# Norm, routing and experts of three mixture layers put into one block each, and a load moved to an earlier stage

## The chip, the cores and the metric

The kernel runs on one core of a Trainium2 chip. Five engines have instruction streams of their own: TensorE (PE) for matrix products, VectorE (DVE) and ScalarE (ACT) for elementwise work, GpSimd (POOL), and SyncE (SP), which in this kernel issues every transfer. They meet by semaphores only. The metric is the device time in microseconds (us), as the median of several executions; one more execution is taken by the hardware profiler, and all rows below are from that one.

## What is computed

A decoder of four layers, each with a self attention, a cross attention and a feed-forward part, on 64 sequences of 64 tokens with 128 features, in float32. Each part is added to the residual after a layer norm. The feed-forward parts of layers 1, 2 and 3 are mixtures of experts; their gates are computed for all tokens and all experts are evaluated. Cut to what matters here:

```python
x = x + _L1_xattn_ref(_layernorm(x), ctx, ...)     # scores get a relative-position term from a table
# layer 1: 8 experts with a bottleneck of 64, the best 2 by logits
logits = xf @ w_gate
gates  = zeros.at[rows, top2_idx].set(softmax(top2_logits))
h = relu(einsum('td,edb->teb', xf, Wd) + bd);  y = 0.5 * (einsum('teb,ebd->ted', h, Wu) + bu)
out = einsum('te,ted->td', gates, y)
...
x = x + _L2_attn_ref(...)                           # a moving average: a kernel of 64 taps per feature, and attention
# layer 2: 8 experts of 256, the best 2 by softmax, weights normalised to sum 1
x1 = silu(einsum('td,efd->tef', xf, w1)); x3 = einsum('td,efd->tef', xf, w3)
out = sum over the 2 chosen of weight * einsum('tef,edf->ted', x1 * x3, w2)
# layer 3: 16 experts of 128 in 4 groups; best 2 groups, best 4 experts in them, and 2 shared experts
scores = sigmoid(logits); s = scores + bias        # a group's score is the sum of its two best s
tw = scores of the chosen 4, / their sum, * 2.5
y = einsum('etf,efd->etd', silu(h) * u, down_w); routed = einsum('etd,te->td', y, combine)
sh = silu(x @ sh_gate_w) * (x @ sh_up_w) @ sh_down_w
return routed + sh
```

## The kernel before

Features lie on the 128 partitions and the 4096 tokens on the columns. `k.x` is the residual and `k.h` the normed input, both kept in SBUF. Work goes by `G` = 8 groups of `GW` = 512 tokens, each of `TPG` = 4 tiles of 128. PSUM has eight banks of 512 columns. The program is a row of stages (`Stage`, `block()`); inside a stage each engine has its own list of instructions and its own loops, and a stage's instructions are issued on an engine in the order in which they are written.

`layer_norm` (line 141) goes through the eight groups: PE takes the mean (line 158), DVE subtracts it (214), ACT squares (181), PE takes the mean of the squares (163), ACT turns it into the reciprocal deviation by a logarithm (188) and an exponential (191), DVE scales (223). It can carry a second job, `side`: in layer 1's feed-forward this is `EmaKernel`, which makes the moving-average kernel on ACT and POOL and has SP store it as rows in DRAM.

`route` (996) is a stage of its own behind the norm. PE multiplies 32 tiles of 128 tokens by the router's weights, two matmul records for each tile (1043), into one bank. DVE then works on all 32 tiles at once, so on 256 elements a partition where there are 8 experts and 512 where there are 16: the largest logit, the exponential on ACT (1095), weights (1142 to 1171), rounds of choosing the best expert (1128 to 1138), and the shares of the chosen (1173 to 1180). Each of these operations waits for the one before it (`Chain.link`). For layer 3 a choice of the two best groups of experts comes before the rounds. PE transposes the weights (1061), ACT copies them out as gates, a row for each expert (1115), and SP stores the rows in DRAM (1070). In layer 3 `route` also computes the two shared experts on PE, ACT and POOL (1048 to 1055, 1081, 1087, 1101 to 1109).

`feed_forward` (842) is the next stage. An expert layer is cut into chunks of 128 hidden features: 4 chunks in layer 1, two experts to a chunk, 16 in layers 2 and 3. For each group and chunk PE makes first products (882, and 885 for the second factor), ACT applies the function (918), DVE multiplies by the second factor (962) and by the gate (969), PE accumulates the second product (891) in bank 6, and at the end of a group DVE adds that bank to the residual (977). PE issues the first products of chunk i+1 ahead of the second product of chunk i. A gate's row is loaded from DRAM, spread over the partitions, by SP (928) into a ring of four.

`l1_xattn` (1481) first computes the relative scores in a stage whose rows SP stores to DRAM (1514), and then runs `softmax_attention` (276), where SP reads them back (342) into a ring of two steps, `l1x_rel`; DVE adds them to the scores of a step (614), takes the largest (618) and subtracts it (620). `EmaKernel.load` issues the two halves of the Toeplitz array of the moving average, which layer 2's attention needs: 64 partitions each, 64 values for each feature, read as overlapping windows of the stored rows. All loads go through `Load` (257), which issues on SP when it is made, and whose `finish` makes every engine wait.

`l1_ffn`, `l2_ffn` and `l3_ffn` (1191 to 1221) call `layer_norm`, `route` and `feed_forward`; `l1_ffn` makes the Toeplitz load between its norm and its routing. `build` (2259) calls the twelve parts in order, and starts with the loads of x, the first weights, the context, the shared weights and layer 2's experts, issued one behind another. Layer 3's experts are loaded later into the place of layer 2's.

Of the kernel before, what the change touches and what calls it, by code (L numbers as in the profile page):

```python
# [21 lines left out]
D = 128  # L22
B, S = 64, 64
T = B * S
GW = 512
# [250 lines left out]
def softmax_attention(k, tag, q, sources, out_w=None, out_b=None, score_bias=None, rel=None, normed=False):  # L276
# [12 lines left out]
    with Stage(nc) as st:  # L289
# [18 lines left out]
        cf = st.sb(tag + "_context", [D, GW])  # L308
# [533 lines left out]
def feed_forward(k, tag, func, chunks, target, out_bias=None, gates=None, tail=None, src=None, store=None):  # L842

# [4 lines left out]
    up = [c[2] is not None for c in chunks]  # L853
    with_sel = [c[4] is not None for c in chunks]
    with_rest = [x or y for x, y in zip(up, with_sel)]
    both = [x and y for x, y in zip(up, with_sel)]
    RING = 4
    picks = sorted({c[4] for c in chunks if c[4] is not None})
    assert picks == list(range(len(picks))) and len(picks) % RING == 0
    final_by = "dve" if any(with_rest) else "act"  # L860
    with Stage(nc) as st:
        h_mm, rest_mm, acted, multiplied, hidden, out_mm, out_done = st.sem(*[f"{tag}_{s}" for s in (
            f"h_mm@pe rest_mm@pe acted@act multiplied@dve hidden@{final_by} out_mm@pe out_done@dve").split()])
        if store is not None:
            stored = st.sem(tag + "_stored@sp")
        if picks:
            spread_in = st.sem(*[f"{tag}_spread_in{i}@sp" for i in range(RING)])
            spread = st.sb(tag + "_gates_spread", [D, RING, GW])
        a = st.sb(tag + "_activated", [D, 2, GW])
        m1 = st.sb(tag + "_multiplied", [D, 2, GW])  # L870
        m2 = st.sb(tag + "_hidden", [D, 2, GW])

        def final(c):
            return a if c[2] is None and c[4] is None else (m2 if c[4] is not None else m1)

        with st.block() as block:
            @block.tensor
            def _(pe):
                def first(g, i):
                    w1, b1, w3, w2, sel = chunks[i]  # L880
                    hg = src[:, bass.ds(g * GW, GW)]
                    m = nc.tensor.matmul(k.bank(i % 2), w1, hg)  # L882
                    m.then_inc(h_mm, 1)
                    if w3 is not None:
                        nc.tensor.matmul(k.bank(2 + i % 2), w3, hg).then_inc(rest_mm, 1)  # L885

                def second(g, i):
# [5 lines left out]
                    if i == n - 1:  # L893
                        if tail is not None:
                            m = nc.tensor.matmul(k.bank(6), tail, gates.plain[:, bass.ts(g, GW)], start=False, stop=True)
# [82 lines left out]


class Gates:  # L980

# [1465 lines left out]
```

## Time and profile before

| | us |
|---|---|
| median of 3 executions | 2666.92 (2665.78 to 2669.14) |
| the profiled execution | 2670.97 |
| its span | 2669.1 |
| PE busy | 2213.4 (83%) |
| DVE busy | 1630.2 (61%) |
| ACT busy | 1074.6 (40%) |
| POOL busy | 416.8 (16%) |

The mean granted TensorE clock is 0.905 of full speed. A busy share over the whole span is an average of stages that differ, so the rows below are taken stage by stage: the time line gives single instructions by start and length, with the idle time before them and what ended it in brackets; the windows give each engine's busy time in a stretch; "xN" merges N records.

### The profile page before, as it was taken

Reading aid. Unit: us, or ns where it says so; the run is one execution under the profiler, and the core shown is the slowest. Engines: PE = TensorE matmul, PEld = TensorE weight load, DVE = VectorE, ACT = ScalarE, POOL = GpSimd, SP = SyncE. Lnnn points to the kernel's source line nnn. Section 1 sums busy time; section 2 is a strip of 40 time slices with the busy share of each in tenths; the row PEclk is TensorE's granted clock in tenths of the full one; section 3 lists DMA queues with packets and bytes.
Section 4 is the critical chain, followed back from the end, with each engine's and each line's share of the span. In section 5 each row is a group of like instructions: output and inputs, shape, how many; then the busy total and the mean of one; then the engine's idle time right before and its main releaser. Section 6 shows DMA issues by size and latency. Waiting matters only on the chain. (4 is left out here: it accounts for less than half of the span.)

```text
span 2669.1 us, 43171 instructions
## 1 busy us (share of the span) xinstructions
PE 2213.4 (83%) x15202; PEld 1225.8 (46%) x15202; DVE 1630.2 (61%) x2138; ACT 1074.6 (40%) x1756; POOL 416.8 (16%) x362
## 2 busy tenths in 40 slices
PE   6988978796666978767888699999777867899999
PEld 3665334433444337435666444444353355344443
DVE  4986248765993352658999355555564285755555
ACT  4764453212554353446667422222523412422222
POOL 1440020011442001004555000000001110500000
PEclk7998989896997997888999799999887976999999
DMA  4000000055335400000000021111100000133333
GB/s 187 2 2 4 0 0 1 1 163 160 104 95 66 120 6 1 0 0 2 3 2 2 2 63 48 51 50 41 54 0 0 0 1 1 26 104 106 106 106 91
DMA packets 66376, 118.22 MB, mean 44 GB/s; under 512 B 23184, under 2 KB 23184, under 8 KB 65552
## 3 DMA queue, kind: packets, MB, share of 16 engines
q1 hardware_dynamic: 66256, 116.50, 15.3%
q8 instruction: 90, 1.47, 0.2%
q14 instruction: 30, 0.25, 0.0%
HBM read 97.01 MB, written 19.46 MB: 44 GB/s over the span
## 5 line engine op out<-in xcount | busy, mean ns | idle before, releaser
L882 PE MATMUL banks<-h_normed,weights_experts 128*128 (+1 forms) x512 | 264.2, 598 | 8.6 <-PEq L1039 8.6
L885 PE MATMUL banks<-h_normed,weights_experts 128*128 (+1 forms) x512 | 263.2, 596 | 0.0
L918 ACT ACTIVATE l3f_activated<-banks 128x512 f32<-128x512 f32 x128 | 76.4, 597 | 259.7 <-PE banks L882 259.7
L918 ACT ACTIVATE l2f_activated<-banks 128x512 f32<-128x512 f32 x128 | 76.4, 597 | 258.8 <-PE banks L882 258.8
L962 DVE TENSOR_TENSOR l2f_multiplied<-l2f_activated,banks 128x512 f32<-128x512 f32 x128 | 87.9, 687 | 147.1 <-PE banks L885 147.1
L962 DVE TENSOR_TENSOR l3f_multiplied<-l3f_activated,banks 128x512 f32<-128x512 f32 x128 | 87.9, 687 | 146.2 <-PE banks L885 146.2
L882 PEld LDWEIGHTS banks<-h_normed,weights_experts 128*128 128x128 f32 x512 | 97.9, 192 | 131.7 <-issue 131.7
L885 PEld LDWEIGHTS banks<-h_normed,weights_experts 128*128 128x128 f32 x512 | 98.0, 191 | 124.0 <-issue 124.0
L364 POOL TENSOR_TENSOR l2x_probs<-l2x_probs,l2x_small 128x1024 f32<-128x1024 f32 x64 | 121.8, 1903 | 140.1 <-DVE l2x_small L628 140.1
L158 PE MATMUL banks<-x_residual,weights_first 128*128 128x512 f32 (+1 forms) x192 | 110.6, 685 | 36.8 <-DMA weights_first<-packed_first 11.7
L891 PE MATMUL banks<-l2f_hidden,weights_experts 128*128 128x512 f32 x256 | 131.5, 595 | 5.4 <-DVE l2f_hidden L969 5.4
L891 PE MATMUL banks<-l3f_hidden,weights_experts 128*128 128x512 f32 x256 | 131.5, 595 | 5.4 <-DVE l3f_hidden L969 5.4
L214 DVE TENSOR_TENSOR h_normed<-x_residual,banks (+1 forms) x96 | 65.6, 683 | 56.7 <-PE banks L158 56.4
L223 DVE TENSOR_TENSOR h_normed<-h_normed,banks (+1 forms) x88 | 60.5, 688 | 62.1 <-ACT banks L191 62.1
L969 DVE TENSOR_TENSOR l3f_hidden<-l3f_multiplied,l3f_gates_spread 128x512 f32<-128x512 f32 x128 | 88.6, 692 | 7.4
L969 DVE TENSOR_TENSOR l2f_hidden<-l2f_multiplied,l2f_gates_spread 128x512 f32<-128x512 f32 x128 | 88.5, 692 | 6.1 <-DMA l2f_gates_spread<-l2f_gate_rows 0.2
L188 ACT ACTIVATE banks<-banks,weights_first (+1 forms) x128 | 83.7, 654 | 10.2 <-PE banks L163 10.2
L618 DVE TENSOR_REDUCE l2x_small<-banks 128x16 f32<-128x1024 f32 x64 | 75.3, 1177 | 19.2 <-PE banks L402 19.2
L402 PE MATMUL banks<-l2x_keys_spread,l2x_queries_spread 32*128 32x128 f32 x1024 | 50.2, 314 | 43.3 <-DVE l2x_probs L620 36.0
L158 PEld LDWEIGHTS banks<-x_residual,weights_first 128*128 128x128 f32 x192 | 40.8, 219 | 92.6 <-issue 92.6
L891 PEld LDWEIGHTS banks<-l2f_hidden,weights_experts 128*128 128x128 f32 x256 | 48.0, 190 | 69.4 <-issue 66.4
L891 PEld LDWEIGHTS banks<-l3f_hidden,weights_experts 128*128 128x128 f32 x256 | 48.0, 190 | 69.4 <-issue 66.4
(475 smaller groups left out, 4697.6 us busy)
## 6 DMA issues: line engine op xcount, KB each, us to landing
l3f_gates_spread<-l3f_gate_rows SPq DMA_DIRECT2D x128, 256.0 KB, 3.5
relative_scores<-l1r_rows SPq DMA_DIRECT2D x64, 256.0 KB, 3.9
l1x_rel<-relative_scores SPq DMA_DIRECT2D x64, 256.0 KB, 3.9
l2f_gates_spread<-l2f_gate_rows SPq DMA_DIRECT2D x64, 256.0 KB, 3.5
l1f_gates_spread<-l1f_gate_rows SPq DMA_DIRECT2D x64, 128.0 KB, 3.0
weights_shared<-packed_shared SPq DMA_DIRECT2D x1, 4255.0 KB, 23.8
l2k_toeplitz<-l2k_rows SPq DMA_DIRECT2D x2, 2048.0 KB, 23.0
weights_experts<-packed_l3f SPq DMA_DIRECT2D x1, 3472.0 KB, 11.2
```

The lines of the kernel that those rows point to most:

```text
L158: nc.tensor.matmul(k.ps[:, c], mean_w, src[:, c]).then_inc(mean_ready, 1)
L188: nc.scalar.activation(v, v, ACT.Ln, bias=eps).then_inc(logged, 1)
L214: nc.vector.tensor_tensor(dst[:, c], src[:, c], k.ps[:, c], ALU.subtract).then_inc(centred, 1)
L223: nc.vector.tensor_tensor(dst[:, c], dst[:, c], k.ps[:, c], ALU.mult).then_inc(scaled, 1)
L364: nc.gpsimd.tensor_tensor(p, p, small[:, 2, m % 4].unsqueeze(2).broadcast_to([128, H, S]), ALU.mult).then_inc(p_ready, 1)
L618: nc.vector.tensor_reduce(mx, raw, AX.X, ALU.max).then_inc(max_ready, 1)
L882: m = nc.tensor.matmul(k.bank(i % 2), w1, hg)
L885: nc.tensor.matmul(k.bank(2 + i % 2), w3, hg).then_inc(rest_mm, 1)
L891: m = nc.tensor.matmul(k.bank(6), chunks[i][3], final(chunks[i])[:, i % 2], start=(i == 0), stop=(i == n - 1 and tail is None))
L918: ins = nc.scalar.activation(a[:, i % 2], k.bank(i % 2), func)
L962: nc.vector.tensor_tensor(m1[:, i % 2], a[:, i % 2], k.bank(2 + i % 2), ALU.mult)\
L969: nc.vector.tensor_tensor(m2[:, i % 2], (m1 if w3 is not None else a)[:, i % 2], spread[:, sel % RING], ALU.mult).then_inc(hidden, 1)
```

## The change

`feed_forward` keeps the two dense layers only. `layer_norm`, `route` and `feed_forward` of the three expert layers become one function, `experts`, in one block, with the router's steps in a class `Routing` that works on a range of tiles. The tokens are routed in two batches: the first `early` groups (two in layers 1 and 2, three in layer 3), then the rest. The logits of the first batch stand in the norm on PE. The transposes of the later groups (`turn`) and the copies of their gates (`evacuate`) stand in the chunks of group `early - 2`, the last of them at its last chunk. In layer 3 the later batch's DVE work is put between the chunks of groups 0 and 1 (`route_rest`), and the two shared experts become the first two chunks of each group, with no gate. The products accumulate in banks 6 and 5 in turn. The norm uses five banks and a ring of two squares.

The EMA work (`side`) moves from the norm of layer 1's feed-forward to the norm of its cross attention, and the Toeplitz load to the place between the relative scores' stage and `softmax_attention`.

```diff
+class Routing:
...
+    def scores(self, dve, batch, t, lg):
...
+    def weigh(self, dve, batch, t):
...
+    def best_groups(self, t):
...
+    def round(self, t, i, topk, v=None, out=None):
...
+    def share(self, t):
...
+def experts(k, tag, func, chunks, target, router_w, E, topk, mode, early, per=1, bias=None, tail=None, store=None):
...
+    batches = [(0, early * TPG), (early * TPG, NT)]
+    NORM_BANKS = (5, 6, 3, 0, 2)
...
+    turn_in = early - 2
+    each = -(-(G - early) // n)
+    ahead = n - -(-(G - early) // each)
+    late = [range(early + (i - ahead) * each, min(early + (i - ahead + 1) * each, G)) if i >= ahead else () for i in range(n)]
...
+                def logits(batch):
+                    t0, t1 = batches[batch]
+                    pe.wait_ge(scaled, count(t1 // TPG))
+                    for t in range(t0, t1):
+                        m = nc.tensor.matmul(lg[batch][:, t - t0, :], k.h[:, t * 128:t * 128 + 128], router_w)
+                    m.then_inc(routing.logits_mm, 1)
+
+                def turn(g):
+                    if g >= 2:
+                        pe.wait_ge(evacuated, count(early if g == early else g - 1))
+                    for t in range(TPG):
+                        m = nc.tensor.transpose(gate_bank(g)[0:E, t * 128:t * 128 + 128], routing.wgt[:, g * TPG + t, :],
+                                                k.w("c_ident"))
+                    m.then_inc(turned, 1)
...
+                def group(g, par, last):
+                    for i in range(n):
+                        if i + 1 < n:
+                            first(g, i + 1)
+                        elif not last:
+                            first(g + 1, 0)
+                        second(g, par, i)
+                        if is_group(g, turn_in):
+                            for later in late[i]:
+                                if later == early:
+                                    pe.wait_ge(routing.ready, count(2))
+                                turn(later)
...
+                for g in range(G):
+                    variance(g)
+                    if g + 3 < G:
+                        mean(g + 3)
+                    if g == early + 1:
+                        logits(0)
+                pe.wait_ge(scaled, count(5))
+                first(0, 0)
+                if mode == "groups":
+                    logits(1)
+                pe.wait_ge(scaled, count(6))
+                pe.wait_ge(routing.ready, count(1))
+                for g in range(early):
+                    turn(g)
+                if mode != "groups":
+                    logits(1)
+                groups(pe, group)
...
+                def evacuate(g):
+                    act.wait_ge(turned, count(g + 1))
+                    nc.scalar.copy(gates.plain[:, g * GW:g * GW + GW], gate_bank(g)[0:E, :]).then_inc(evacuated, 1)
+
+                def group(g, par, last):
                     for i, (w1, b1, w3, w2, sel) in enumerate(chunks):
                         act.wait_ge(h_mm, count(g * n + i + 1))
...
+                        ins.then_inc(acted, 1)
+                        if is_group(g, turn_in):
+                            for later in late[i]:
+                                evacuate(later)
...
+                    if g == G - 2:
+                        exponential(0)
+                if mode == "groups":
+                    exponential(1)
+                for g in range(early):
+                    evacuate(g)
+                if mode != "groups":
+                    exponential(1)
+                nc.scalar.preload_act_table(func)
+                groups(act, group)
...
+                def group(g, last):
+                    for i in range(P - (RING if last else 0)):
+                        if is_group(g, early - 1) and i == P - RING:
+                            keep(1)
+                        sp.wait_ge(hidden, count(g * n + last_of[i] + 1))
+                        load(g + (i + RING) // P, (i + RING) % P)
...
+                def route_rest(g, i):
+
+                    t = batches[1]
+                    at_chunk = g * n + i
+                    if at_chunk == 2:
+                        routing.weigh(dve, 1, t)
+                    if at_chunk == 6:
+                        routing.best_groups(t)
+                    for r in range(topk):
+                        if at_chunk == 10 + 4 * r:
+                            routing.round(t, r, topk)
+                    if at_chunk == 10 + 4 * topk:
+                        routing.share(t)
...
+                    if g == G - 3:
+                        routing.scores(dve, 0, batches[0], lg[0])
+                routing.weigh(dve, 0, batches[0])
                 if mode == "groups":
+                    routing.best_groups(batches[0])
+                for r in range(topk):
+                    routing.round(batches[0], r, topk)
+                    if r == 1 and mode == "groups":
+                        routing.scores(dve, 1, batches[1], lg[1])
+                routing.share(batches[0])
+                if mode != "groups":
+                    routing.scores(dve, 1, batches[1], lg[1])
+                    routing.weigh(dve, 1, batches[1])
+                    for r in range(topk):
+                        routing.round(batches[1], r, topk)
+                    routing.share(batches[1])
+                groups(dve, group)
...
-def l1_ffn(k, ema):
-
-    layer_norm(k, k.x, k.h, "l1f_ln", side=ema)
-    windows = ema.load()
...
+def l1_ffn(k):
+
+    experts(k, "l1f", ACT.Relu, [(k.w(f"l1f_wd_{i}"), k.w(f"l1f_bd_{i}"), None, k.w(f"l1f_wu_{i}"), i) for i in range(4)],
+            k.x, k.w("l1f_gate"), 8, 2, "logits", 2, per=2, tail=k.w("l1f_bu"))
...
+    experts(k, "l3f", ACT.Silu, shared + routed, k.x, k.w("l3f_router"), 16, 4, "groups", 3, bias=k.w("l3f_bias"), store=out)
...
-def l1_xattn(k):
+def l1_xattn(k, ema):
...
-    layer_norm(k, k.x, k.h, "l1x_ln")
+    layer_norm(k, k.x, k.h, "l1x_ln", side=ema)
...
+    windows = ema.load()
     softmax_attention(k, "l1x", ("l1x_wq", "l1x_bq"), [(k.ctx, "l1x_wk", "l1x_bk", "l1x_wv", "l1x_bv", None)],
                       rel=rel, normed=True)
+    windows.finish()
```

## Rows read from the trace of the kernel before

**Rows 1.** Busy time by stretch: us, engines' busy us, PEclk, DMA share, GB/s

```profile
1502.00:1504.00 2.00, 2.00 (x11) 2.00 (x11) 0.00 (x0) 0.00 (x0) 0.00 (x0) 0.50 0.00 0
...
1534.00:1874.00 340.00, 333.64 (x768) 145.77 (x768) 180.75 (x264) 77.35 (x129) 0.00 (x0) 0.99 0.18 49
...
660.00:700.00 40.00, 29.65 (x476) 21.35 (x467) 39.21 (x41) 23.58 (x40) 17.45 (x12) 0.94 0.37 101
```

**Rows 2.** Time line, layer 2: start us, length us, operation [idle before <-releaser]

```profile
1499.20 0.69 DVE L223 TENSOR_TENSOR h_normed<-h_normed,banks 128x512 f32<-128x512 f32 x1 [0.64 <-ACT banks L191]
...
1500.62 13.45 PE L1043 MATMUL banks<-weights_experts,h_normed 128*128 128x8 f32 x64 [2.83 <-PEq L153]
...
1514.11 0.42 DVE L1162 TENSOR_REDUCE l2f_route_one<-banks 128x32 f32<-128x256 f32 x1 [14.22 <-PE banks L1043]
...
1524.37 5.56 PE L1061 MATMUL banks<-weights_first,l2f_route_weights 128*8 128x128 f32 x32 [10.30 <-DVE l2f_route_weights L1180]
...
1541.85 1.02 PE L891 MATMUL banks<-l2f_hidden,weights_experts 128*128 128x512 f32 x2
...
1542.85 0.69 DVE L969 TENSOR_TENSOR l2f_hidden<-l2f_multiplied,l2f_gates_spread 128x512 f32<-128x512 f32 x1
...
1544.43 1.02 PE L891 MATMUL banks<-l2f_hidden,weights_experts 128*128 128x512 f32 x2
```

**Rows 3.** Page, part 5: costliest groups, layer 3's expert loop

```profile
L918 ACT ACTIVATE l3f_activated<-banks 128x512 f32<-128x512 f32 x128 | 76.4, 597 | 259.7 <-PE banks L882 259.7
...
L962 DVE TENSOR_TENSOR l3f_multiplied<-l3f_activated,banks 128x512 f32<-128x512 f32 x128 | 87.9, 687 | 146.2 <-PE banks L885 146.2
...
L891 PE MATMUL banks<-l3f_hidden,weights_experts 128*128 128x512 f32 x256 | 131.5, 595 | 5.4 <-DVE l3f_hidden L969 5.4
```

**Rows 4.** Time line, layer 1: norm's end, Toeplitz load, expert products

```profile
834.92 0.69 DVE L223 TENSOR_TENSOR h_normed<-h_normed,banks 128x512 f32<-128x512 f32 x1 [0.95 <-ACT banks L191]
...
835.95 13.10 SPq L267 DMA_DIRECT2D l2k_toeplitz<-l2k_rows  x2
...
876.40 1.02 PE L891 MATMUL banks<-l1f_hidden,weights_shared 128*128 128x512 f32 x2
...
883.54 0.69 PE L891 MATMUL banks<-l1f_hidden,weights_shared 128*128 128x512 f32 x1 [0.52 <-DVE l1f_hidden L969]
```

**Rows 5.** Time line, layer 3: norm's end, one reciprocal, second chunk's product

```profile
2249.05 0.69 DVE L223 TENSOR_TENSOR h_normed<-h_normed,banks 128x512 f32<-128x512 f32 x1 [0.64 <-ACT banks L191]
...
2265.62 3.35 DVE L1145 RECIPROCAL l3f_route_weights<-l3f_route_weights 128x512 f32<-128x512 f32 x1
...
2333.95 1.02 PE L891 MATMUL banks<-l3f_hidden,weights_experts 128*128 128x512 f32 x2
```

**Rows 6.** The tile l2f_gates: ns min/median/max, first and last start

```profile
L1115 ACT COPY l2f_gates<-banks x8: 570/575/575, 1525.4 to 1530.1; 8x512 f32<-8x512 f32 x8
```

**Rows 7.** Time line, layer 1's cross attention: scores loaded and first used

```profile
628.74 17.76 SPq L342 DMA_DIRECT2D l1x_rel<-relative_scores  x7
...
638.24 1.22 DVE L614 TENSOR_TENSOR l1x_probs<-banks,l1x_rel 128x1024 f32<-128x1024 f32 x1 [16.59 <-PE banks L402]
...
644.49 1.23 DVE L614 TENSOR_TENSOR l1x_probs<-banks,l1x_rel 128x1024 f32<-128x1024 f32 x1 [2.52 <-PE banks L402]
```

**Rows 8.** Tiles l2k_toeplitz, then l1x_rel: landing after issue

```profile
DMA to landing us min/median/max: 16.8/23.0/29.1
...
DMA to landing us min/median/max: 3.6/3.9/5.0
```

**Rows 9.** DMA issues: count, KB each, median us from issue to landing

```profile
weights_shared<-packed_shared SPq DMA_DIRECT2D x1, 4255.0 KB, 23.8
...
weights_experts<-packed_l3f SPq DMA_DIRECT2D x1, 3472.0 KB, 11.2
...
weights_experts<-packed_l2f SPq DMA_DIRECT2D x1, 3076.0 KB, 29.9
...
x_residual<-x_in SPq DMA_DIRECT2D x1, 2048.0 KB, 8.5
```

More of the change, by code:

```diff
@@ L839, in _, with feed_forward @@
                 turns(dve, step)
[L842 removed]
+def feed_forward(k, tag, func, chunks, target, out_bias, src=None):
     nc, n = k.nc, len(chunks)
     src = k.h if src is None else src
[L853 to L860, printed above, removed]
[L861 to L868 removed]
+    with Stage(nc) as st:
+        h_mm, hidden, out_mm, out_done = st.sem(*[f"{tag}_{s}" for s in "h_mm@pe hidden@act out_mm@pe out_done@dve".split()])
         a = st.sb(tag + "_activated", [D, 2, GW])
[L870 to L874, printed above, removed]
         with st.block() as block:
@@ new lines, in _, with keep, load, put @@
+                if mode == "groups":
+                    exponential(1)
[5 more added lines that the diff above has]
+                groups(act, group)
+            @block.sync
+            def _(sp):
+                def keep(batch):
+                    g0, g1 = ((0, early), (early, G))[batch]
+                    c = slice(g0 * GW, g1 * GW)
+                    sp.wait_ge(evacuated, count(g1))
+                    nc.sync.dma_start(gates.dram[:, c], gates.plain[:, c]).then_inc(kept, 16)
+                    sp.wait_ge(kept, count(16 * (batch + 1)))
+                def load(g, i):
+                    for p in range(per):
+                        nc.sync.dma_start(spread[gates.width * p:gates.width * (p + 1), i % RING],
+                                          gates.row(i * per + p, at(g))).then_inc(spread_in[i % RING], 16)
+                def put(g):
+                    sp.wait_ge(out_done, count(g + 1))
+                    nc.sync.dma_start(store[:, at(g)], target[:, at(g)]).then_inc(stored, 16)
+                def group(g, last):
[4 more added lines that the diff above has]
+                        load(g + (i + RING) // P, (i + RING) % P)
+                    if store is not None:
+                        put(g)
+                keep(0)
+                for i in range(RING):
+                    load(0, i)
+                for g in range(early):
+                    group(g, False)
+                with sp.Fori(early, G - 1) as g:
+                    group(g, False)
+                group(G - 1, True)
+                if store is not None:
+                    sp.wait_ge(stored, count(16 * G))
```

469 lines of the change are left out of this document (230 added, 239 removed).

## The prediction

> **What bounds the kernel now.** First the busy time by stretch. In the expert loop of layer 2 TensorE is busy 333.64 of 340 us at a granted clock of 0.99, beside 180.75 for VectorE and 77.35 for ScalarE [rows 1]. The loop is bound by TensorE; one chunk takes 1544.43 − 1541.85 = 2.58 us [rows 2]. Two engines have free time in it: in layer 3's loop ScalarE waits 259.7 us for first products, and VectorE 146.2 us, 1.14 us for each of 128 chunks [rows 3]. Then the time line from the end of each norm to the product of the second expert chunk. It is a serial stretch: logits, a chain of small VectorE operations, transposes, copies, gate loads. It lasts 1541.85 − 1499.89 = 41.96 us in layer 2 [rows 2], 876.40 − 835.61 = 40.8 in layer 1 [rows 4], and 2333.95 − 2249.74 = 84.2 in layer 3, where the shared experts stand in it too [rows 5]. That much can at most be won. Last the DMA views, since the diff also moves the Toeplitz load.
>
> **Prices.** The 64 logits matmuls take 13.45 us, 0.21 each [rows 2], and run at a granted clock of 0.50 while TensorE is busy 2.00 of 2.00 us [rows 1]. A linked VectorE operation on 256 elements takes 0.42 us and one on 512 takes 0.69 [rows 2]. On the line between the two, with 0.035 for the gap, 64 elements cost 0.255, 192 cost 0.39 and 320 cost 0.52. The reciprocal takes 3.35 us for 512 [rows 5], so about 1.3 for 192 and 2.1 for 320. Thirty-two transposes take 5.56 us at the low clock [rows 2], 0.17 each; I take 0.2 for those ahead of the loop and half of 0.17 in it.
>
> The Trainium skill ("TensorE: Matmul & The Clock Gate", Part 1: The HAM clock gate) has the clock follow how busy the engine has lately been. The row does not agree: the engine is busy throughout and the clock is at its lower level. By the row 48 late logits cost 10.1 us; by the rule they cost half, and the sum below would be 10 us lower over two layers.
>
> **Layer 2.** Two groups are routed first, six later. By program order the six are not beside the experts: TensorE issues their 48 logits right behind the first two groups' transposes, and VectorE does all their operations before its first expert multiply. The new path: 16 early logits among the norm's matmuls (at half of 0.21, 1.7) and the exponential put the norm's end off by 1.85; 20 operations on 64 elements 5.05; eight transposes 1.7; 48 logits 10.3; 22 operations and an exponential on 192 elements 8.75; two multiplies 1.6; a second product and the next two first products at the low clock 4.9. Sum 34.2 instead of 41.96: −7.8. The two copies, the row store and the first gate loads lie under the 10.3 of logits; without that cover they would cost two copies of 0.57 [rows 6] and two transfers, some 7 us.
>
> Then the late transposes. In group 0 they stand behind second(i) on TensorE, and their copy stands ahead of activation i+1 on ScalarE. So activation i+1, queued behind the copy, waits for second(i); VectorE's multiply waits for that, and second(i+1) for the multiply. From the start of second(i): 1.02 for it [rows 2], 0.45 for four transposes with the end of the last, 0.57 for the copy [rows 6], 0.60 for the activation [rows 3], twice 0.69 for the multiplies [rows 2], 0.13 for gaps: 4.15 against 2.58, +1.57. Five of these, and a sixth at the group's border, where before already loses 5.4/8 = 0.7 [rows 3], at +0.7: +8.55. **Layer 2: +0.8.**
>
> **Layer 1**, the same way: 1.85 + 17 operations 4.25 + transposes 1.75 + logits 10.2 + 20 operations 7.65 + one multiply 0.85 + products 3.4 = 29.95 against 40.8: −10.85. In group 0 two groups are transposed and copied at each of three chunks; I get 4.07 + 4.07 + 4.92 = 13.06 where before has 883.54 − 876.40 = 7.14 [rows 4]: +5.9. **Layer 1: −4.9.**
>
> **Layer 3.** Three groups first. Norm's end +2.9 (24 logits and the exponential). Then VectorE alone, on 192 elements: weighing 2.1, best groups 5.9, 26 operations of four rounds 10.1, the later groups' scores 0.5, shares 1.8; in all 20.4. Transposes 2.4; two pairs of first products and a second, 7.1. Sum 32.8 against 84.2: −51.4. The shared experts, which stood beside the routing, become 16 more chunks: 16 × 2.58 = +41.2. The other five groups are routed in lumps between chunks. A lump's cover is VectorE's 1.14 of idle time and the slack of the product behind it, 1544.43 − (1542.85 + 0.69) = 0.89 [rows 2], about 2.0 together. Weighing 3.1, best groups 6.95, rounds 3.1, 3.65, 3.65 and 3.1, shares 2.2 stand above it by 1.1 + 4.95 + 1.1 + 1.65 + 1.65 + 1.1 + 0.2 = +11.8. Late transposes 4 × 1.57 and 0.85 at the border: +7.1. A group now begins with a shared chunk that needs no gate multiply, so the 5.4 us at the borders [rows 3] go: −5.4. **Layer 3: +3.3.** POOL loses its work, which ended nothing.
>
> **The Toeplitz load** is the largest term. It leaves a place beside layer 1's routing where SP had nothing else to send [rows 4], so nothing is won there. It comes to stand in SP's queue ahead of the first relative scores of layer 1's cross attention. Those are issued at 628.74 and first used at 638.24, where VectorE waits for TensorE, not for the load; the second use is at 644.49 [rows 7]. The Toeplitz transfers keep SP 13.10 us [rows 4] and land 16.8 and 29.1 us after issue [rows 8], the second one 0.6 + 29.1 = 29.7 after the first began: 658.4. Do loads of one queue pass each other? At the start the inputs are issued in a row, and their landing times rise with the bytes ahead of them: 8.5 for x, 23.8 for the shared weights, 29.9 for layer 2's experts, while the larger load of layer 3's experts, alone, lands in 11.2 [rows 9]. So I let the scores land behind the Toeplitz, at about 660.4 instead of being used at 638.2: +22.2. The three VectorE operations of a step, each some 1.23, fill 3.7 of the 6.25 between first uses, so a late start gets 2.5 back: +19.7. Behind that the attention is bound by VectorE, 39.21 of 40 us [rows 1], and gives no more back. Lower end: only SP's 13.10 counts, 628.74 + 13.1 + 5.0 (the longest landing of a scores load [rows 8]) = 646.8, +8.6 − 2.5 = +6.1; below that 0, if nothing is held. Upper end +23. I take the value by the start's rows, which show the same queue with large loads in it.
>
> The Trainium skill ("DMA: Bandwidth & Descriptors", Queues, rings and completion order) says that completion is not FIFO per issuing engine. The landing times at the start rise in order, so the trace does not show it; by the page the term would lie between 0 and 6.1.
>
> The making of the EMA kernel on ScalarE and POOL moves from one norm to another of the same shape, about 1.0 more there and 1.0 less here.
>
> **Sum.** +19.7 − 4.9 + 0.8 + 3.3 = +18.9, on the profiled execution's 2670.97: 2689.9. That execution lies 4.05 above the median of 2666.92, so the median comes to 2686.
>
> **Rivals.** *B: the Toeplitz load does not hold the scores.* For it: the scores are only 256 KB a load. Against it: the landing times at the start. 2686 − 19.7 = 2666, no change; or 2672 where SP's issue alone counts.
>
> *C, the faster side: the late work fits the loop's free time*, ScalarE's 259.7 and VectorE's 146.2 us. Then 8.55 + 5.9 + 7.1 + 11.8 = 33.4 fall away: 2652.6. It decides at whether a copy of 0.57, or a lump above 2.0, goes between two chunks without moving the next product. Against it: the copy stands ahead of the activation in ScalarE's order, and best groups alone is 6.95.
>
> *D: the 48 late logits of layers 1 and 2 run at the higher clock.* That is −5 each: 2676. Against it: in the trace the logits drop to 0.50 right behind a norm. It is what the Trainium skill's clock rule, above, would give.
>
> *E: the early logits take the clock to 0.50 for the norm's tail and the first chunks.* Three tails at some 1.6, up to 4 in layer 1's short group, 1 each in the others: +10, 2696.
>
> That the change does not do what it says is in the forecast as far as I see it: in layers 1 and 2 the rest is routed ahead of the experts.
>
> **How the numbers follow.** Forecast 0.60, with a range of its own of 2677 to 2695 (±4 on lumps and transposes, +3.3 on the Toeplitz, some clock); B 0.14, C 0.08, D 0.08, E 0.10. The predicted time is 2686. The range leaves out C and the ends of B and E: 2666 to 2698. A measurement of this kernel can tell about 0.2%, 5.3 us, from no change. Faster by more: C and some of B, 0.11. Within it: B where nothing is held, 0.12. Slower: 0.77.
>
> **What would show it.** First use of relative scores at about 660, ended by a load (right), or still at 638 (B). In layer 2's group 0, the last chunks' second products 4.15 apart, and in layer 3 gaps at chunks 2, 6, 10 and on (right), or 2.58 throughout (C). The late logits at 0.5, or at 1.0 (D). The second chunk's product 34 us (layer 2) and 33 us (layer 3) after the old end of the norm. The queue reading is the worst miss, 20 us; next come the lumps.

## The result, and the profile after

The changed kernel takes 2690.47 us (median of 5) beside 2666.92 for the kernel before: ratio 1.0088, interval 1.0075 to 1.0101, so slower by 23.5 us. Its profiled execution took 2689.55 us, 18.6 more than that of the kernel before; single executions of one kernel lie up to 6 us from its median here, and the rows below divide this difference of two executions. The page's first part, busy time, share of the span and instructions of each engine:

```profile
span 2687.8 us, 41939 instructions
...
PE 2209.6 (82%) x15202; PEld 1220.2 (45%) x15202; DVE 1639.2 (61%) x2254; ACT 1059.1 (39%) x1734; POOL 378.8 (14%) x338
```

TensorE is busy for 4 us less and the span is 18.7 longer. Each stage ends with VectorE's last addition to the residual, so the starts of those additions in the two time lines divide the difference (us):

| stage | before, end | after, end | change in this stage | forecast |
|---|---|---|---|---|
| all ahead of layer 1's cross attention | 526.22 | 524.48 | −1.7 | 0 |
| layer 1, cross attention | 813.53 | 832.93 | +21.1 | +19.7, and +1.0 for the EMA work |
| layer 1, experts | 944.68 | 957.29 | −6.8 | −4.9, and −1.0 for the EMA work |
| layer 2, attention | 1171.26 | 1186.57 | +2.7 | 0 |
| layer 2, cross attention | 1480.66 | 1496.37 | +0.4 | 0 |
| layer 2, experts | 1873.27 | 1890.50 | +1.5 | +0.8 |
| layer 3, both attentions | 2227.81 | 2245.06 | 0.0 | 0 |
| layer 3, experts | 2665.36 | 2684.08 | +1.5 | +3.3 |
| sum | | | +18.7 | +18.9 |

Layer 1's cross attention alone accounts for the loss. The 1.7 us ahead of it, where nothing was changed, are a difference between the two executions. The time line of after there, where SPq is SP's issuing of transfers, answers to [rows 7]:

```profile
628.33 11.95 SPq L267 DMA_DIRECT2D l2k_toeplitz<-l2k_rows  x2
...
640.56 13.21 SPq L343 DMA_DIRECT2D l1x_rel<-relative_scores  x1
...
653.82 0.60 SPq L343 DMA_DIRECT2D l1x_rel<-relative_scores  x1
...
660.28 1.23 DVE L615 TENSOR_TENSOR l1x_probs<-banks,l1x_rel 128x1024 f32<-128x1024 f32 x1 [38.80 <-DMA l1x_rel<-relative_scores]
...
663.93 1.22 DVE L615 TENSOR_TENSOR l1x_probs<-banks,l1x_rel 128x1024 f32<-128x1024 f32 x1
```

The Toeplitz transfers come first in SP's queue. SP is at them until 640.3, and then stands 13.21 us in the issue of the first scores load alone, so that it issues the second at 653.82. VectorE waits 38.80 us for the scores, which it adds at 660.28 instead of 638.24. The second use follows at once, with no gap. The landing times, Toeplitz first, scores second, answer to [rows 8]:

```profile
DMA to landing us min/median/max: 15.9/22.3/28.7
...
DMA to landing us min/median/max: 3.6/3.9/18.4
```

The worst landing of a scores load goes from 5.0 to 18.4 us; the median, 3.9, is what it was. The load with 18.4 is the first, issued at 640.56: it lands at 659.0, 1.3 us behind the second Toeplitz transfer (issued at 629.05, landed 28.7 us later). The second load takes 6.4 us from issue to landing and lands 1.2 us behind the first, at 660.2, and the first use follows it by 0.1.

Layer 2's routing, which answers to [rows 2]:

```profile
1519.06 0.69 DVE L1254 TENSOR_TENSOR h_normed<-h_normed,banks 128x512 f32<-128x512 f32 x1 [0.64 <-ACT banks L1167]
...
1526.50 10.25 PE L1088 MATMUL banks<-weights_experts,h_normed 128*128 128x8 f32 x48
...
1536.79 0.36 DVE L941 TENSOR_REDUCE l2f_one<-banks 128x24 f32<-128x192 f32 x1 [12.09 <-PE banks L1088]
...
1545.47 0.68 DVE L1275 TENSOR_TENSOR l2f_multiplied<-l2f_activated,banks 128x512 f32<-128x512 f32 x1
...
1546.93 2.07 PE L1112 MATMUL banks<-l2f_hidden,weights_experts 128*128 128x512 f32 x2 [6.58 <-DVE l2f_hidden L1282]
```

Behind the norm's last scale (1519.06) the later 48 logits start only at 1526.50 and take 10.25, VectorE stands idle for 12.09, and its chain for the other six groups ends where the first multiply starts, at 1545.47: the rest is routed ahead of the experts. Later in the same group, with a transpose in a chunk:

```profile
1574.52 1.02 PE L1112 MATMUL banks<-l2f_hidden,weights_experts 128*128 128x512 f32 x2
1575.38 0.60 PE L1095 MATMUL banks<-weights_first,l2f_weights 128*8 128x128 f32 x4
...
1576.01 0.57 ACT L1176 COPY l2f_gates<-banks 8x512 f32<-8x512 f32 x1 [4.13 <-PE banks L1095]
1576.49 0.58 ACT L1182 ACTIVATE l2f_activated<-banks 128x512 f32<-128x512 f32 x1
...
1577.11 0.69 DVE L1275 TENSOR_TENSOR l2f_multiplied<-l2f_activated,banks 128x512 f32<-128x512 f32 x1 [3.48 <-ACT l2f_activated L1182]
...
1578.58 1.13 PE L1112 MATMUL banks<-l2f_hidden,weights_experts 128*128 128x512 f32 x2 [0.88 <-DVE l2f_hidden L1282]
```

From one second product to the next it is 4.06 us here and 4.16 in the chunks that follow, where a chunk without a transpose takes 2.58; 0.88 of it is TensorE waiting for VectorE, which waits for ScalarE, whose activation stands behind the copy. Two of layer 3's lumps, weighing and best groups:

```profile
2300.02 1.02 PE L1112 MATMUL banks<-l3f_hidden,weights_experts 128*128 128x512 f32 x2
...
2303.59 1.13 PE L1112 MATMUL banks<-l3f_hidden,weights_experts 128*128 128x512 f32 x2 [0.83 <-DVE l3f_hidden L1282]
...
2311.41 1.02 PE L1112 MATMUL banks<-l3f_hidden,weights_experts 128*128 128x512 f32 x2
...
2318.59 2.08 PE L1112 MATMUL banks<-l3f_hidden,weights_experts 128*128 128x512 f32 x2 [4.43 <-DVE l3f_hidden L1282]
```

The second products stand 3.57 and 7.18 apart.

### The profile page after: what moved, and what is told of

It reads as the page before. It is cut to its first block and busy times, and to the rows that moved or that the text cites. A ratio compares the mean times of both kernels' runs of the same rounds, so it can differ in the third digit from the quotient of the medians.

```text
span 2687.8 us, 41939 instructions
## 1 busy us (share of the span) xinstructions
PE 2209.6 (82%) x15202; PEld 1220.2 (45%) x15202; DVE 1639.2 (61%) x2254; ACT 1059.1 (39%) x1734; POOL 378.8 (14%) x338
## 5 line engine op out<-in xcount | busy, mean ns | idle before, releaser
L1102 PE MATMUL banks<-h_normed,weights_experts 128*128 128x512 f32 (+1 forms) x544 | 281.3, 599 | 0.0
L1104 PE MATMUL banks<-h_normed,weights_experts 128*128 128x512 f32 (+1 forms) x544 | 279.5, 595 | 0.0
L1182 ACT ACTIVATE l3f_activated<-banks 128x512 f32<-128x512 f32 x144 | 85.7, 596 | 283.1 <-PE banks L1102 283.1
L1275 DVE TENSOR_TENSOR l3f_multiplied<-l3f_activated,banks 128x512 f32<-128x512 f32 x144 | 98.7, 686 | 159.0 <-PE banks L1104 140.8
L1104 PEld LDWEIGHTS banks<-h_normed,weights_experts 128*128 128x128 f32 x544 | 104.3, 192 | 132.1 <-issue 132.1
L1102 PEld LDWEIGHTS banks<-h_normed,weights_experts 128*128 128x128 f32 x544 | 103.5, 192 | 125.3 <-issue 124.9
L1112 PE MATMUL banks<-l2f_hidden,weights_experts 128*128 128x512 f32 x256 | 133.1, 602 | 15.8 <-DVE l2f_hidden L1282 15.8
L158 PE MATMUL banks<-x_residual,weights_first 128*128 (+1 forms) x144 | 86.5, 712 | 31.8 <-DMA weights_first<-packed_first 11.3
L621 DVE TENSOR_TENSOR l2x_probs<-banks,l2x_small 128x1024 f32<-128x1024 f32 x64 | 78.4, 1224 | 2.2
L365 POOL TENSOR_TENSOR l1x_probs<-l1x_probs,l1x_small 128x1024 f32<-128x1024 f32 x32 | 60.8, 1902 | 129.4 <-DVE l1x_small L629 129.4
L548 ACT COPY l2x_probs_turned<-banks 128x1024 f32<-128x1024 f32 x64 | 64.7, 1011 | 35.7 <-PE banks L414 35.2
L214 DVE TENSOR_TENSOR h_normed<-x_residual,banks (+1 forms) x72 | 49.2, 683 | 48.4 <-PE banks L158 48.4
## 6 DMA issues: line engine op xcount, KB each, us to landing
weights_shared<-packed_shared SPq DMA_DIRECT2D x1, 4255.0 KB, 23.4
```

Source lines behind the costliest of these rows:

```text
L158: nc.tensor.matmul(k.ps[:, c], mean_w, src[:, c]).then_inc(mean_ready, 1)
L365: nc.gpsimd.tensor_tensor(p, p, small[:, 2, m % 4].unsqueeze(2).broadcast_to([128, H, S]), ALU.mult).then_inc(p_ready, 1)
L548: nc.scalar.copy(pt[:, m % 2].rearrange("p j q -> p (j q)"), k.ps[:, 6 * 512:8 * 512]).then_inc(pt_sb, 1)
L621: nc.vector.tensor_tensor(out, raw, mx.unsqueeze(3).broadcast_to([128, NQ, NQ, S]), ALU.subtract)\
L1102: nc.tensor.matmul(k.bank(i % 2), w1, hg).then_inc(h_mm, 1)
L1112: m = nc.tensor.matmul(out_bank(par), chunks[i][3], final(chunks[i])[:, i % 2], start=(i == 0), stop=(i == n - 1 and tail is None))
```

## The experiments

**The Toeplitz load put back**, all else as changed:

```diff
+    windows = ema.load()
     experts(k, "l1f", ...)
+    windows.finish()
...
-    windows = ema.load()
     softmax_attention(k, "l1x", ...)
-    windows.finish()
```

> The changed kernel with the Toeplitz load alone put back: issued ahead of layer 1's expert block instead of ahead of the relative scores' loads. Theory (the scores' loads stand behind the Toeplitz transfers): first use of relative scores returns from 660 to about 638 us, the end of layer 1's cross attention comes 19.4 us earlier, and the time falls from 2690.5 to about 2671, ratio to before 1.0015. The load then lies beside layer 1's norm and routing and holds no gate load. Rival (the 19 us come from the kernel-making work in the norm, or from traffic that is lost wherever it stands): the time stays near 2690.

Measured: 2670.05 us, ratio 1.0012 (1.0003 to 1.0021). The first use of the scores:

```profile
638.11 1.23 DVE L615 TENSOR_TENSOR l1x_probs<-banks,l1x_rel 128x1024 f32<-128x1024 f32 x1 [16.68 <-PE banks L403]
```

It is back at 638.11, waiting for TensorE as in [rows 7]. The whole of the loss but some 3 us goes with this one line. What is left is not the expert layers': in the profiled executions these come to −5.5, +1.6 and +2.6 us against before, −1.3 in sum, while layer 2's attention, which the change does not touch, takes 4.2 us longer. The transfers still take 28.6 us to land, now beside layer 1's norm.

**The move alone**, in the kernel before, with the expert layers as they were:

```diff
-    layer_norm(k, k.x, k.h, "l1x_ln")
+    layer_norm(k, k.x, k.h, "l1x_ln", side=ema)
...
+    windows = ema.load()
     softmax_attention(k, "l1x", ...)
+    windows.finish()
...
-    layer_norm(k, k.x, k.h, "l1f_ln", side=ema)
-    windows = ema.load()
+    layer_norm(k, k.x, k.h, "l1f_ln")
```

> The kernel before with the move of the EMA work and of the Toeplitz load alone, expert layers untouched. Theory: the move by itself costs what it costs in the changed kernel, 19.4 less the 1.0 that layer 1's norm gets back and the 1.0 that the other norm loses: 2686, ratio 1.0073; first use of relative scores at about 660. Rival (part of the loss belongs to the new blocks): 2676 or less.

Measured: 2689.77 us, ratio 1.0092 (1.0076 to 1.0108). The first use of the scores:

```profile
660.87 1.22 DVE L615 TENSOR_TENSOR l1x_probs<-banks,l1x_rel 128x1024 f32<-128x1024 f32 x1 [38.86 <-DMA l1x_rel<-relative_scores]
```

The same wait, to a tenth of a microsecond. The move alone costs what the whole change costs, 0.7 us apart in the medians of 4 and 5 executions: the blocks bring nothing and lose nothing in sum that these runs could tell. The expected 2686 lies just under the lower end of the interval, 2687; where the 3 us come from stays open.

**The Toeplitz load by ScalarE**, at the same place:

```diff
-            nc.sync.dma_start(to, source).then_inc(loaded, 16)
+            (by or nc.sync).dma_start(to, source).then_inc(loaded, 16)     # by = nc.scalar for the Toeplitz
```

> The changed kernel with the two Toeplitz transfers issued by ScalarE at the same place, so that only the queue differs. Theory A (loads of one queue are served in order): the first relative scores, issued on SP at about 628.7, land in about 5 us; ScalarE stands some 13 us in its own issue, so the first use comes at 638 + 13 = 651 and the time at about 2681. Theory B (the sixteen transfer engines are shared and full, whatever the queue): the scores' landing stays at 15 us or more, first use at 655 to 665, time 2688 or above.

Measured: 2686.90 us, ratio 1.0077 (1.0063 to 1.009). The time line, and the landing times, Toeplitz first:

```profile
627.54 16.25 ACTq L267 DMA_DIRECT2D l2k_toeplitz<-l2k_rows  x2
...
652.46 1.23 DVE L615 TENSOR_TENSOR l1x_probs<-banks,l1x_rel 128x1024 f32<-128x1024 f32 x1 [31.67 <-PE banks L403]
```

```profile
DMA to landing us min/median/max: 20.2/28.0/35.8
...
DMA to landing us min/median/max: 3.6/3.9/10.0
```

The first use, at 652.46, waits for TensorE again, not for a load: beside a busy queue of another engine the scores are there in time. So what holds them in the changed kernel is their place in SP's queue. The sharing of the transfer engines shows too, and is smaller: the worst scores landing is 10.0 instead of 5.0, and the Toeplitz takes 35.8 instead of 28.7. ScalarE stands 16.25 us in its own issue, so the attention starts late for another reason. First use was expected at 651; the time was expected at 2681 and came 6 higher, since the attention did not get 2.5 us back this time (its first two uses are 6.25 apart again) and ScalarE's issue took 3 us more than SP's 13.10 of [rows 4].

**Half of the Toeplitz ahead**, the other half put back:

```diff
-    windows = ema.load()
+    windows = ema.load(0)          # one transfer of 2048 KB ahead of the scores
...
+    windows = ema.load(1)          # the other ahead of layer 1's experts
```

> The changed kernel with one of the two Toeplitz transfers ahead of the relative scores and the other one ahead of layer 1's expert block. SP's own issue is then 0.6 us in both cases that matter, since only the second transfer's issue took 11 us. Theory (what holds the scores is the bytes ahead of them in the queue): one transfer lands 15.9 us after its issue, at about 644.5, the first scores behind it at 646.5, first use 14 us earlier than with both: time 2690.5 - 14 = 2676.5, or 2674 if the late start gets less back. Rival (it is SP's time in issuing, or a fixed cost of the overlapping windows): first use at 638, time 2671, as with both put back; or at 660 still.

Measured: 2677.51 us, ratio 1.0033 (1.0023 to 1.0042).

```profile
626.81 0.67 SPq L267 DMA_DIRECT2D l2k_toeplitz<-l2k_rows  x1
627.75 10.86 SPq L343 DMA_DIRECT2D l1x_rel<-relative_scores  x1
...
638.66 0.60 SPq L343 DMA_DIRECT2D l1x_rel<-relative_scores  x1
...
645.21 1.22 DVE L615 TENSOR_TENSOR l1x_probs<-banks,l1x_rel 128x1024 f32<-128x1024 f32 x1 [25.31 <-DMA l1x_rel<-relative_scores]
```

```profile
DMA to landing us min/median/max: 15.8/15.8/15.8
...
DMA to landing us min/median/max: 3.6/3.9/16.1
```

SP issues this transfer in 0.67 us, and yet the scores are first used at 645.21, 18.4 us after the transfer's issue; with both transfers it was 32.0 us. So the hold goes with what is ahead in the queue. The run does not take SP's time in issuing away: SP now stands 10.86 us in the issue of the first scores load, where 0.6 was expected, and issues the second at 638.66. The landings tell the two apart. The first load lands 16.1 us after its issue, at 643.9, 1.3 us behind the Toeplitz transfer (642.6). The second lands 1.2 us behind the first (645.1, 6.4 us after its issue), although it was issued 10.9 us later, and in the changed kernel it was 1.2 again for loads issued 13.3 us apart. In the kernel before, with no Toeplitz ahead, the first four scores loads land 1.0 to 1.2 us apart too. The loads land one behind another as soon as the queue comes to them, and SP's long issue adds nothing to that. Whether the bytes or the number of small pieces ahead set the time is not told apart: a Toeplitz transfer of 2048 KB in pieces of 256 bytes takes 15.8 us, and x, of the same size, 8.5 [rows 9].

**The copies of late gates one activation later**, with the Toeplitz put back:

```diff
                         if is_group(g, turn_in):
-                            for later in late[i]:
+                            for later in (late[i - 1] if i else ()):
                                 evacuate(later)
```

(the last ones follow the first activation of the next group, and in layer 3 the last of the group).

> As the kernel with the Toeplitz load put back (expected at 2671), and each copy of late gates put one activation later on ScalarE, so that activation i+1 no longer stands behind the copy that waits for the transposes behind product i. Theory: a chunk with a late transpose goes from 4.16 to about 3.0 us (2.58 and the transposes' 0.45): layer 2 some 6 us, layer 3 some 4.5, layer 1 some 3, in all 13.5, so 2657.5. Rival (the wait is for the transposes on TensorE or for the copy's bank, not for ScalarE's order): no gain, 2671.

Measured: 2654.54 us, ratio 0.9948 (0.9933 to 0.9964). In layer 2:

```profile
1550.81 1.02 PE L1112 MATMUL banks<-l2f_hidden,weights_experts 128*128 128x512 f32 x2
1551.67 0.60 PE L1095 MATMUL banks<-weights_first,l2f_weights 128*8 128x128 f32 x4
...
1553.83 1.02 PE L1112 MATMUL banks<-l2f_hidden,weights_experts 128*128 128x512 f32 x2
```

A chunk with a transpose takes 3.02 us instead of 4.16, and TensorE no longer waits. The expert stages are shorter than with the Toeplitz put back by 3.5, 6.7 and 4.5 us (layers 1, 2, 3). The cost was ScalarE's order; the 0.44 that is left above 2.58 is the transposes themselves.

**Layer 3's later routing two operations a chunk**, with the Toeplitz put back:

```diff
                 def route_rest(g, i):
-                    t = batches[1]
                     at_chunk = g * n + i
-                    if at_chunk == 2:
-                        routing.weigh(dve, 1, t)
-                    if at_chunk == 6:
-                        routing.best_groups(t)
...
+                    for _ in range(2 if at_chunk >= 2 else 0):
+                        next(rest, None)           # rest: the same operations, in the same order
```

> As the kernel with the Toeplitz load put back (expected at 2671), and layer 3's later routing handed out two operations a chunk over chunks 2 to 28 instead of in seven lumps. Theory (a lump costs what it exceeds the cover of about 2.0 us a chunk): all but the chunk with the reciprocal fit, the gaps of 1.0 to 6.3 us at chunks 2, 6, 10 and on close, and 12 us go: 2659. Rival (VectorE's idle time between two multiplies is not to be had for linked operations): each of 27 chunks grows by about 0.5 and nothing is won, 2671.

Measured: 2659.80 us, ratio 0.9971 (0.996 to 0.9983). Second products at the start of layer 3's first group:

```profile
2285.63 1.02 PE L1137 MATMUL banks<-l3f_hidden,weights_experts 128*128 128x512 f32 x2
...
2288.85 1.12 PE L1137 MATMUL banks<-l3f_hidden,weights_experts 128*128 128x512 f32 x2 [0.48 <-DVE l3f_hidden L1311]
...
2292.11 1.13 PE L1137 MATMUL banks<-l3f_hidden,weights_experts 128*128 128x512 f32 x2 [0.42 <-DVE l3f_hidden L1311]
...
2294.79 1.02 PE L1137 MATMUL banks<-l3f_hidden,weights_experts 128*128 128x512 f32 x2
...
2297.36 1.02 PE L1137 MATMUL banks<-l3f_hidden,weights_experts 128*128 128x512 f32 x2
```

The chunk with the reciprocal grows to 3.22, the next, with layer 3's bias and the six pair sums, to 3.26, and behind one of 2.68 they are 2.58 apart. Layer 3's experts take 428.3 us instead of 440.1. VectorE's idle time is to be had by small pieces and not by lumps.

**The late logits of layers 1 and 2 ahead of the wait for the first routing**, with the Toeplitz put back:

```diff
                 first(0, 0)
-                if mode == "groups":
-                    logits(1)
+                logits(1)
                 pe.wait_ge(scaled, count(6))
                 pe.wait_ge(routing.ready, count(1))
                 for g in range(early):
                     turn(g)
-                if mode != "groups":
-                    logits(1)
```

(and on ScalarE the later exponential ahead of the first copies).

> As the kernel with the Toeplitz load put back (expected at 2671), and in layers 1 and 2 the 48 late logits put ahead of TensorE's wait for the first routing, with the late exponential ahead of the first copies. Theory: the 5.4 us in which TensorE waits there take half of the 10.2 us of logits, and the first multiply comes about 6 us earlier in each of the two layers: 2659. Rival (the first gates' transposes, copies, store and load, which now start 5 us later, end last): 2 us or less in each, 2667 to 2671.

Measured: 2652.64 us, ratio 0.9942 (0.9927 to 0.9957). Layer 1's experts gain 4.3 us and layer 2's 10.0, where 6 was expected in each. Layer 2's logits:

```profile
1496.48 7.04 PE L1088 MATMUL banks<-weights_experts,h_normed 128*128 128x8 f32 x48 [0.37 <-DVE h_normed L1248]
```

They start 6.7 us earlier, counted from the end of the stage before, and take 7.04 us instead of 10.24, which makes up the 10.0. Layer 1's start 4.6 us earlier and take 9.63 instead of 10.25. Why the lengths differ, the last section shows.

**All four edits together:**

> The Toeplitz load put back and the three edits of late_copy, fine_lumps and early_logits together. Theory (the losses are separate in place and add): 2690.5 - 19.5 - 13.5 - 12 - 12 = 2633.5, ratio to before 0.9875, faster than both kernels. Rival (they share one cause, or what is won at one place is waited for at the next): 2645 or more.

Measured: 2621.78 us, ratio 0.9833 (0.9817 to 0.9848), faster than the kernel before by 46 us. Its page, first part:

```profile
span 2617.2 us, 41941 instructions
...
PE 2188.4 (84%) x15202; PEld 1210.4 (46%) x15202; DVE 1638.5 (63%) x2254; ACT 1060.1 (41%) x1734; POOL 378.7 (14%) x338
```

The sum of the parts' measured medians is 2690.5 − 20.4 − 15.5 − 10.3 − 17.4 = 2626.9, 5 us above what came, so the losses add and were separate; these medians are of different chips, each within a few us. The expert stages take 114.1, 377.6 and 423.6 us, against 131.2, 392.6 and 437.6 in the kernel before. A second set:

> The kernel with all four edits once more, beside the two others on one chip: 2621.8 again, ratio to before 0.983.

Measured: 2620.48 us, ratio 0.9826 (0.9808 to 0.9845).

**Layer 2's later routing in the loop too:**

```diff
-                        if mode == "groups" and isinstance(g, int) and g < 2:
+                        if mode != "logits" and isinstance(g, int) and g < 2:
                             route_rest(g, i)
```

(and the later batch's chain ahead of the loop left out for layer 2).

> The kernel with all four edits, and in layer 2 the later batch's weighing, rounds and shares handed out two operations a chunk in the loop, as in layer 3, instead of ahead of the first multiply. Theory (the first gate loads end next): VectorE's 7.6 us go, but the gate row is issued at 1491.3 and lands 3.5 us later, so the first gate multiply moves from 1496.6 to 1494.9 only: 1.7 us, 2620. Rival 1 (VectorE's chain was the last wait by itself): 5 to 7 us, 2615. Rival 2 (the added operations lengthen the chunks): slower, 2625 or more.

Measured: 2623.64 us, ratio 0.9833 (0.9814 to 0.9852): nothing against the kernel with four edits. The first multiply and the first gate multiply of layer 2 here, and then in the kernel with four edits:

```profile
1496.89 0.69 DVE L1305 TENSOR_TENSOR l2f_multiplied<-l2f_activated,banks 128x512 f32<-128x512 f32 x1 [3.49 <-ACT l2f_activated L1204]
1501.41 0.69 DVE L1312 TENSOR_TENSOR l2f_hidden<-l2f_multiplied,l2f_gates_spread 128x512 f32<-128x512 f32 x1 [3.84 <-DMA l2f_gates_spread<-l2f_gate_rows]
```

```profile
1495.91 0.68 DVE L1304 TENSOR_TENSOR l2f_multiplied<-l2f_activated,banks 128x512 f32<-128x512 f32 x1
1496.62 0.69 DVE L1311 TENSOR_TENSOR l2f_hidden<-l2f_multiplied,l2f_gates_spread 128x512 f32<-128x512 f32 x1
```

With VectorE's chain gone the gate multiply waits 3.84 us for the gates' load. It comes 39.32 us after the end of layer 2's cross attention (1462.09) instead of 39.90 (1496.62 − 1456.72). In the kernel with four edits the load had landed 1.3 us ahead of the gate multiply (issued at 1491.35, landed at 1495.30), so VectorE's chain was the last wait there, by that much. Here the load takes 4.6 us to land instead of 3.9, and 0.6 was won where 1.7 was expected.

## Why the prediction was right

The range and the sign held, and so did the profiled times: 2689.9 was forecast for the profiled execution and 2689.55 came. The median was forecast 4.5 too low. The step that failed there is the last one: 4.05 was taken off because the profiled execution of before lay above its median, and the one of after lay 0.9 below its own. A single execution's distance from its median does not carry over to another kernel.

That the profiled time came within 0.4 us is luck in part. The five executions of the changed kernel spread from 2686.9 to 2695.9, and by the table the misses of the terms cancel: −1.7 ahead of layer 1's cross attention, +0.4 in it, −0.9, +0.7 and −1.8 in the three expert layers, +3.1 in layer 2's two attentions. Their sum is −0.2.

The Toeplitz term, +19.7, was the step that decided, and it was right in its parts. Counted from the end of the stage before, the loads begin 1.3 us later than before (forecast 1.0, for the EMA work) and the first use comes 23.8 us later, so 22.4 are the hold (forecast 22.2); the attention got 2.6 back (it took 175.3 us from first use to its end, and now 172.7; forecast 2.5). That the first use fell on 660.28, where 660.4 was forecast, is chance: the execution was 1.7 us ahead at that stage's start, which the forecast did not have. Rival B needed the scores to pass the Toeplitz in their queue. The run with the other queue says that they do so only from another engine's queue, and the landings of the run with half the load say that it is the place in the queue and not SP's issue. The Trainium skill ("DMA: Bandwidth & Descriptors", Queues, rings and completion order) says that completion is not FIFO per issuing engine; the same section has descriptors consumed in ring order on each transfer engine. The landings, 1.3 us behind the last Toeplitz transfer in both runs, agree with that second sentence. The prediction's 0 to 6.1 by the page took the first sentence alone; no scores load on SP passed a Toeplitz transfer ahead of it here.

Layer 2's path was forecast at 34.2 us to the second chunk, and came to 35.7: its norm's last scale ended 23.4 us after the stage before began its last addition, where 19.2 plus 1.85 was forecast. That 2.3 is at the head of the norm. The first centre waited 3.62 us instead of 1.83 for a mean: TensorE began its first mean 2.6 us after the start of the last addition instead of 1.5, and the granted clock in its first 4 us is 0.58, where it was 1.00 before. The forecast had neither. The late transposes were forecast at 4.15 a chunk and came at 4.16; rival C, which had them and the lumps fit, had ScalarE's order against it, and the run that changed that order alone took 15.5 us away. Layer 1's experts came 0.9 better than forecast. Here the clock was on the other side: the first six mean products of its norm take 2.81 us, where before took 4.48. The lumps: weighing +1.0 (forecast 1.1), best groups +4.6 and 1.7 in the chunk behind it at the lower clock (4.95), rounds +1.05, 1.6, 1.5 and 1.05 (1.1, 1.65, 1.65, 1.1). Layer 3 came 1.8 better than forecast, and the gain is ahead of the loop: its second chunk's product starts 52.4 us after the last addition of the stage before, where the forecast makes it 21.9 + 32.8 = 54.7.

Of the other rivals, D (the late logits at the higher clock) did not come in the changed kernel: 0.50 for all 48, in both layers. E did not come either: in all three layers the granted clock is still 1.00 when the norm ends, and behind the early logits of layer 2 the variances take 1.02 to 1.13 us. The one thing nobody forecast is layer 2's attention, +2.7 us with not a line of it changed. It goes with the granted clock in the first 100 us of that stage. The clock is 0.81 before and with the move alone, which take 226.6 us there, and 0.74 in the changed kernel, which takes 229.3. The kernel with four edits has 0.80 and 225.3 us in one profiled execution, and 0.73 and 229.6 in the other. So the same code takes either time, and what sets the clock there was not tried and stays open.

The losses that the prediction saw in the blocks were real, and no more than order: three edits that take no work away make the blocks worth 46 us.

## What to carry to other kernels

Before a large load is moved to an earlier place, look at what is issued behind it on the same queue and when that is first used: a load of 4 MB that nobody waits for yet cost some 20 us because a load of 256 KB stood behind it. Work that is put "beside" a loop is beside it only if it is behind the loop's own next instruction on each engine, and in pieces smaller than the idle time between two of them: in layer 3's experts the same operations cost some 12 us in seven lumps and 1.4 in pieces of two. And a wait that is idle time of TensorE is the place for its own later work, as for the logits here.

## What the runs showed of the hardware that was not expected

The granted clock at which the logits start goes with what stood right ahead of them. First the changed kernel, in the wait before its 48 late logits and in their first part, then the kernel that has them right behind the norm and the first products (us, busy time of PE, PEld, DVE, ACT and POOL, granted clock, DMA share, GB/s):

```profile
1521.00:1524.50 3.50, 0.00 (x0) 0.00 (x0) 3.02 (x15) 0.00 (x0) 0.00 (x0) 0.81 0.00 0
1526.50:1530.00 3.50, 3.50 (x19) 3.50 (x18) 0.00 (x0) 0.57 (x1) 0.00 (x0) 0.50 0.07 9
```

```profile
1496.50:1500.00 3.50, 3.50 (x32) 3.50 (x32) 3.02 (x15) 0.00 (x0) 0.00 (x0) 1.00 0.02 5
1500.00:1503.50 3.50, 3.50 (x19) 3.45 (x20) 1.21 (x6) 0.00 (x0) 0.00 (x0) 0.53 0.00 0
```

Behind a wait of 5.4 us they run at the lower of the two levels (0.50, 1.2 GHz) from the start, 19 in 3.5 us. Right behind full products they begin at the higher one (1.00, 2.4 GHz), 32 in 3.5 us, and fall to the lower while TensorE is busy all the time. The Trainium skill ("TensorE: Matmul & The Clock Gate", Part 1: The HAM clock gate) has the clock follow the engine's busyness; a busy share of 3.50 in 3.50 us at 0.53 does not agree. This is why the early logits gained 10 us in layer 2, not 6.

How long they keep the higher level is not fixed by the code. In the same kernel layer 1's 48 late logits, behind a wait of 1.23 us, keep it for 0.9 us and take 9.63. In the two profiled executions of the kernel with four edits the same logits take 9.60 and 7.08:

```profile
831.01 9.60 PE L1113 MATMUL banks<-weights_shared,h_normed 128*128 128x8 f32 x48 [1.23 <-DVE h_normed L1279]
```

```profile
831.64 7.08 PE L1113 MATMUL banks<-weights_shared,h_normed 128*128 128x8 f32 x48 [1.23 <-DVE h_normed L1279]
```

So one profile of such a stage can be 2.5 us off by the clock alone.
